# C through DRAM, four input banks and a new order of TensorE's work around a selective scan

**Profiler page.** How to read it: one execution, slowest core, us unless ns; L and a number is a source line. 1 busy time by engine, 2 the same in 40 slices (tenths; PEclk the granted TensorE clock), 3 DMA queues, 4 the chain that set the end, 5 groups by cost and what they waited for, 6 DMA issues and landing times.

```text
span 118.2 us, 1990 instructions; the slowest of 8 cores (114.3 to 118.2 us)
## 1 busy us (share of the span) xinstructions
PE 102.3 (87%) x734; PEld 83.8 (71%) x734; DVE 64.3 (54%) x138; ACT 62.0 (52%) x151; POOL 48.2 (41%) x65
## 2 busy tenths in 40 slices
PE   6889995699999999745997996993889999999991
PEld 5556884389779999532777995992779876676780
DVE  0017259964516589876298944049619328952401
ACT  2135869745008999992559751360296523342510
POOL 7000049928912975999999940025000010000000
PEclk9999999555579999999999999999999999999999
DMA  2999999999993000000000000000000000000001
GB/s 47 231 254 305 303 325 336 325 319 334 329 354 136 0 3 0 6 3 0 0 0 0 0 0 0 6 0 0 0 6 6 0 0 0 0 0 0 0 0 44
DMA packets 2760, 10.85 MB, mean 92 GB/s; under 512 B 440, under 2 KB 952, under 8 KB 2368
## 3 DMA queue, kind: packets, MB, share of 16 engines
q1 hardware_dynamic: 2448, 10.35, 27.5%
q10 hardware_dynamic: 304, 0.39, 1.2%
HBM read 10.61 MB, written 0.13 MB: 91 GB/s over the span
## 4 chain that ended last, share of the span: by engine, by line
PE 64%; ACT 9%; DVE 8%; POOL 7%; issue 5%; DMA 5%; DVEq 0%; POOLq 0%
PE ps L1158 10%; PE ps L983 6%; PE ps L1148 5%; DMA st_in<-in_start 5%; PE ps L1013 5%; ACT dA L486 3%; PE ps L1098 3%; POOL pb L354 3%; PE ps L1000 2%; PE ps L1030 2%; PE ps L1086 2%; DVE mxf L771 2%; PE ps L956 2%; PE ps L904 2%; PE ps L911 2%
## 5 line engine op out<-in xcount | busy, mean ns | idle before, releaser
L719 DVE TENSOR_TENSOR_SCAN hb<-dA,ps 128x512 f32<-128x512 f32 x15 | 17.9, 1213 | 10.4 <-PE ps L983 6.5
L983 PEld LDWEIGHTS ps<-diag,duT 128*128 128x128 f32 x96 | 15.0, 232 | 2.8 <-issue 1.5
L983 PE MATMUL ps<-diag,duT 128*128 128x128 f32 x96 | 15.8, 320 | 0.5 <-ACT duT L480 0.5
L354 POOL TENSOR_TENSOR pb<-hb,csb 128x256 f32<-128x256 f32 x15 | 10.9, 738 | 9.5 <-ACT csb L490 7.3
L1000 PE MATMUL ps<-pb,cst 128*128 128x256 f32 x32 | 10.8, 420 | 3.7 <-POOL pb L354 3.7
L486 ACT ACTIVATE dA<-dt_sb,negA 128x255 f32<-128x255 f32 x30 | 13.0, 502 | 0.0
L1158 PE MATMUL ps<-w13s,bT 128*128 128x352 f32 x40 | 12.6, 461 | 0.0
L1158 PEld LDWEIGHTS ps<-w13s,bT 128*128 128x128 f32 x40 | 7.4, 190 | 3.4
L1000 PEld LDWEIGHTS ps<-pb,cst 128*128 128x128 f32 x32 | 5.1, 197 | 5.3 <-POOL pb L354 5.0
L570 ACT ACTIVATE raw_gu<-ps,r_half 128x176 f32<-128x176 f32 x10 | 4.1, 408 | 8.3 <-PE ps L1158 8.3
L664 DVE SCALAR_TENSOR_TENSOR cv<-ps,st_in,cv 128x255 f32<-128x255 f32 (+2 forms) x6 | 2.8, 480 | 7.3 <-ACT cv L443 7.2
(11 more groups left out here) (235 smaller groups left out, 225.0 us busy)
## 6 DMA issues: line engine op xcount, KB each, us to landing
w13s<-in_w SPq DMA_DIRECT2D x2, 1760.0 KB, 21.4
w2s<-in_w SPq DMA_DIRECT2D x1, 1792.0 KB, 28.0
raw_gu<-in_w_gu SPq DMA_DIRECT2D x3, 512.0 KB, 10.8
raw_dn<-in_w_dn SPq DMA_DIRECT2D x1, 768.0 KB, 13.5
wo<-in_w_o SPq DMA_DIRECT2D x1, 512.0 KB, 14.1
con<-in_cons SPq DMA_DIRECT2D x1, 406.0 KB, 9.9
st_in<-in_start SPq DMA_DIRECT2D x1, 288.0 KB, 5.6
wkv<-in_w_kv SPq DMA_DIRECT2D x1, 256.0 KB, 7.0
```

The lines of the kernel that those rows point to most:

```text
L354: g.tensor_tensor(pb[:, n % 3], hb[:, n % 3, :, L - OWN:], c, ALU.mult).then_inc(sem["p"], 1)
L719: v.tensor_tensor_scan(flat(hb[:, n % 3]), flat(dA[:, n % 3]), ps[:, input_bank(n), :], 0.0, ALU.mult, ALU.add).then_inc(sem["h"], 1)
L983: mm = pe.matmul(to, duT[:, t, e * P:e * P + P], diag[:, t, DIAG.index(n), :], start=True, stop=True)
```

**Old kernel.**

| What | Value |
|---|---|
| time, 3 runs | 120.12, 122.39, 127.89 us (median 122.39) |
| profiled execution | 120.06 us, span of its slowest core 118.2 us (core 1) |
| spans of the eight cores | 114.3 to 118.2 us |
| busy, of 118.2 us | TensorE 102.3, VectorE 64.3, ScalarE 62.0, GpSimd 48.2 us |
| chain that ended last | TensorE 64%, ScalarE 9%, VectorE 8%, GpSimd 7% |
| first scan of state 0, last scan ends (core 1) | 22.1 us, 54.4 us |
| DMA engines | over 90% busy from about 3 to 35 us |

**Task.**

```python
dt = softplus(dt_proj(dt_low) + dt_proj_b)          # (256 channels, 256 positions)
A = -exp(A_log)                                     # (256 channels, 16 states)
def step(state, inp):
    d, b, c, u = inp
    state = state * exp(d[..., None] * A) + (d * u)[..., None] * b[:, None, :]
    return state, einsum('bdn,bn->bd', state, c)
y = (scan(step) + D * u) * silu(z)
k = layernorm_per_head(context @ Wk + bk)           # keys of the attention behind
```

**Patch.** C, 16 rows of 128 values, is copied from PSUM to SBUF, stored in DRAM, and read back by two transfers that each give every partition all rows (5 states, then 11). The loads that are not yet issued follow behind them on the same queue. The selection columns, the split of C into a high and a low part, the four spreads and their copies fall away; the two banks they used become a fourth input bank and a free one. On TensorE the key products move behind the step-size products, and the turning of du is split around the product of the query weights. The keys' squares, their variance and its inverse root, the skip term D*u and the value products move from behind the scan into it, and the rounding of piece 6 comes earlier.

```diff
# SyncE
-            for name, dst, src in (start, wkv, wkvd, wgu0, xz, cons, wq, wgu1, wgu2, wdn, xo, wo, wgate, w13a, w13b, w2): ...
+            for name, dst, src in (start, wgu0, wkv, wkvd, xz, cons, wq, wgu1): ...
+            s.wait_ge(sem["c_row"], 1)
+            s.dma_start(c_dram, c_row[:, :]).then_inc(sem["c_dram"], 16)
+            s.wait_ge(sem["c_dram"], 16)
+            for name, n0, n1 in (("csb_a", 0, C_FIRST), ("csb_b", C_FIRST, NS)):
+                rows = c_dram[n0:n1, :].rearrange("(a n) l -> a (n l)", a=1).to_broadcast([P, (n1 - n0) * OWN])
+                load(name, csb[:, n0:n1, :].rearrange("p n l -> p (n l)"), rows)
+            for name, dst, src in (wgu2, wdn, xo, wo, wgate, w13a, w13b, w2): ...
# GpSimd
-                    g.wait_ge(sem["cb_sb"], n // 4 + 1)
+                    loaded(g, "csb_a" if n < C_FIRST else "csb_b")
-                    yield T["scan"] + T["d"] * (10.4 + 1.5 * step) + 1
+                    yield T["scan"] + T["d"] * (7.4 + 1.5 * step) + 1
                     rounding_step(6, step)
# ScalarE
+                a.activation(c_row[:, :], ps[0:NS, CPB, L - OWN:L], ACT.Copy, scale=0.5).then_inc(sem["c_row"], 1)
-                    if n in SPREAD_READ:
-                        r = SPREAD_READ.index(n)
-                        a.wait_ge(sem["cb"], r + 1)
-                        a.activation(csb[:, 4 * r:4 * r + 4, :], ps[:, CB[r % 2], :]..., ACT.Copy).then_inc(sem["cb_sb"], 1)
-                yield T["scan"] + T["d"] * 14.6
+                yield T["scan"] + T["d"] * 6.8
                 a.wait_ge(sem["kc"], 1)
                 a.activation(flat(ksq[:, :, :]), ps[:, KB, :], ACT.Square).then_inc(sem["ksq"], 1)
+                yield T["scan"] + T["d"] * 11.1
+                (logarithm and exponential of the keys' variance, before behind the scan)
# TensorE
-            return (0, 1, 3)[(n - 1) % 3]
+            return (0, 1, 3, 4)[(n - 1) % 4]
+                keep_up(7, 4)
                 pe.wait_ge(sem["setup"], 1)
                 (step-size products, C and B products)
                 (key products: before, ahead of this wait)
+                (spread of B's first row)
+                turned_du(0)
                 (product of the query weights)
+                pe.wait_ge(sem["duT"], 1)
+                turned_du(1)
-                        if n >= 4:
-                            pe.wait_ge(sem["h"], n - 2)
+                        if n >= 5:
+                            pe.wait_ge(sem["h"], n - 3)
-                    if n in SPREAD:
-                        spread(SPREAD.index(n))
+                        if k == NS - 2:
+                            pe.wait_ge(sem["h"], NS - 2)
+                            (the value products, before behind the scan)
-                        if k == NS - 1:
-                            pe.matmul(ps[:, KC, :], cBD, flat(ksq), start=True, stop=True).then_inc(sem["kvar"], 1)
+                        if k == 9:
                             pe.wait_ge(sem["ud"], 2)
                             pe.matmul(ps[:, YB, 0:D], ident, flat(ud), start=False, stop=False)
```

More of the change, by code:

```diff
@@ L35 @@
 SCALED = tuple(n for n in range(1, NS) if n not in DIAG)
-SPREAD, SPREAD_READ = (1, 3, 5, 8), (2, 5, 9, 12)
+C_FIRST = 5
 YLAG = 3
-CROWS, B0, BCROWS = 48, 64, 80
+B0, BCROWS = 32, 48
 V_CW, V_CB, V_DTB, V_AL, V_D, V_GS, V_US, V_PAST, V_G, V_CUB = 0, 8, 10, 12, 44, 46, 52, 58, 59, 63
@@ L70 @@
 MAGS = 4
-MAG_BANK = {2: 7, 1: 4, 3: 5, 4: 4, 5: 5}
+MAG_BANK = {2: 5, 1: 7, 3: 5, 4: 7, 5: 5}
 SMALL = 4.158883083359672
@@ L175, in build @@
         bt = sb("bt", [P, T2, NS])
-        cstack = sb("cstack", [CROWS, OWN], F32R)
+        c_row = sb("c_row", [NS, OWN])
         bTs = sb("bTs", [BCROWS, L])
@@ L284, in build @@
         VAR1 = 2
-        VB = 0, 2
-        GU = 6, 7, 1, 3, 4, 5
-        DN = 0, 2
+        VB = 0, 4
+        GU = 6, 2, 1, 3, 7, 5
+        DN = 0, 4
         X2C = 1, 3
-        QB, VAR2, QV, VBB = 5, 4, 6, 7
+        QB, VAR2, QV, VBB = 5, 2, 6, 7
         PVB = 0, 1, 4, 5
@@ L301, in gate_up, with load @@
                 return f"wgu{i}", raw_gu[:, i * QW:i * QW + QW], w_gu[:, i * QW:i * QW + QW]
-            for name, dst, src in (("start", st_in[:, :], start), ("wkv", wkv[:, :], w_kv), ("wkvd", wkvd[:, :], w_kvd), gate_up(0),
-                                   ("xz", xzs[:, :, :], xz), ("cons", con[:, :], cons), ("wq", wqT[:, :, :], w_q), gate_up(1), gate_up(2),
-                                   ("wdn", raw_dn[:, :], w_dn), ("xo", xT[:, :, :], xo_in), ("wo", wo[:, :, :], w_o), ("wgate", wgate[:, :, :], w_gate),
+            def load(name, dst, src):
+                s.dma_start(dst, src).then_inc(came[name], 16)
+            for name, dst, src in (("start", st_in[:, :], start), gate_up(0), ("wkv", wkv[:, :], w_kv), ("wkvd", wkvd[:, :], w_kvd), ("xz", xzs[:, :, :], xz),
+                                   ("cons", con[:, :], cons), ("wq", wqT[:, :, :], w_q), gate_up(1)):
+                load(name, dst, src)
+            s.wait_ge(sem["c_row"], 1)
[4 more added lines that the diff above has]
+                load(name, csb[:, n0:n1, :].rearrange("p n l -> p (n l)"), rows)
+            for name, dst, src in (gate_up(2), ("wdn", raw_dn[:, :], w_dn), ("xo", xT[:, :, :], xo_in), ("wo", wo[:, :, :], w_o), ("wgate", wgate[:, :, :], w_gate),
                                    ("w13a", w13s[:, 0], w13[:, 0]), ("w13b", w13s[:, 1], w13[:, 1]), ("w2", w2s[:, :, :], w2)):
-                s.dma_start(dst, src).then_inc(came[name], 16)
+                load(name, dst, src)
             s.wait_ge(sem["xo"], 1)
@@ L338, in main @@
                 g.tensor_scalar(halfD[:, :], vec[:, V_D:V_D + 2], 0.5, None, ALU.mult).then_inc(sem["small"], 1)
+                rounding_step(0, 0)
+                rounding_step(0, 1)
                 for e in range(2):
@@ L448, in main @@
                 conv_tanh(0)
+                magnitude(0)
+                u_copy(0)
+                conv_tanh(1)
+                a.preload_act_table_set("natural_log_exp_and_others")
+                softplus_terms(0)
+                a.wait_ge(sem["c_ps"], 1)
+                a.activation(c_row[:, :], ps[0:NS, CPB, L - OWN:L], ACT.Copy, scale=0.5).then_inc(sem["c_row"], 1)
+                a.activation(bTs[B0:BCROWS, 0:P], ps[B0:BCROWS, CPB, 0:P], ACT.Copy, scale=vec[B0:BCROWS, V_PAST:V_PAST + 1]).then_inc(sem["bT_sb"], 1)
@@ L449, in main @@
+                a.activation(bTs[B0:BCROWS, P:L], ps[B0:BCROWS, CPB, P:L], ACT.Copy, scale=0.5).then_inc(sem["bT_sb"], 1)
+                u_copy(1)
+                softplus_terms(1)
                 al = vec[:, V_AL:V_AL + 2 * NS].rearrange("p (a n) -> p a n", a=2)
                 a.activation(negA[:, :, :], al, ACT.Exp).then_inc(sem["act_const"], 1)
+                a.wait_ge(sem["act_const"], 2)
+                a.activation(negA[:, :, :], negA[:, :, :], ACT.Copy, scale=-1.0).then_inc(sem["act_const"], 1)
@@ L451, in main @@
                 a.wait_ge(sem["act_const"], 3)
[L452 to L460, removed]
@@ L469, in main @@
[L469 to L474, removed]
-                a.wait_ge(sem["zeros"], 1)
[L476 to L480, removed]
@@ L481, in main @@
-                for n in range(1, NS):
+                a.wait_ge(sem["zeros"], 1)
+                first_decay(0)
+                turned_du(0)
+                first_decay(1)
+                raw_keys(0)
+                turned_du(1)
+                decays(1)
+                raw_keys(1)
+                for n in range(2, NS):
                     yield T["scan"] + T["d"] * n - 1
@@ L484, in main @@
                         a.wait_ge(sem["h"], n - 2)
-                    for e in range(2):
-                        a.activation(dA[:, n % 3, e, 1:L], dt_sb[:, e, 1:L], ACT.Exp, scale=negA[:, e, n:n + 1]).then_inc(sem["dA"], 1)
-                    if n in SPREAD_READ:
-                        r = SPREAD_READ.index(n)
-                        a.wait_ge(sem["cb"], r + 1)
-                        a.activation(csb[:, 4 * r:4 * r + 4, :], ps[:, CB[r % 2], :].rearrange("p (n l) -> p n l", n=4), ACT.Copy).then_inc(sem["cb_sb"], 1)
+                    decays(n)
                     if n + 3 in SCALED:
                         scaled(n + 3)
[L494 to L499, removed]
                 yield T["y"] + 1
@@ L574, in main, with first_decay, decays, turned_du @@
                             a.activation(hT[:, c0:c1, :].rearrange("p m q -> p (m q)"), ps[:, HTB[i % 2], 0:(c1 - c0) * P], ACT.Copy).then_inc(sem["hT"], 1)
+            def first_decay(e):
+                a.wait_ge(sem["dt"], e + 1)
+                a.activation(dA[:, 0, e, 1:L], dt_sb[:, e, 1:L], ACT.Exp, scale=negA[:, e, 0:1]).then_inc(sem["dA"], 1)
+            def decays(n):
+                for e in range(2):
+                    a.activation(dA[:, n % 3, e, 1:L], dt_sb[:, e, 1:L], ACT.Exp, scale=negA[:, e, n:n + 1]).then_inc(sem["dA"], 1)
+            def turned_du(e):
```

(116 more changed lines are left out.)

56 lines of the change are left out of this document (19 added, 37 removed).

**Effect.** Faster: a run takes 6.3% less time than it did.

The changed kernel takes 112.91 us (median of 4 runs, 112.67 to 113.72) against 121.81 us of the kernel before, run beside it (4 runs, 120.12 to 127.89). The ratio is 0.9368 with a 95% interval of 0.9257 to 0.9478. The profiled execution took 112.67 us, with a span of 110.9 us on its slowest core, core 3; the eight spans go from 104.9 to 110.9 us.

The account below looks back on a forecast made before the run. TensorE paces ahead of the scan; behind the first four states all engines near 1.5 us a state bound the gain. 1.2 + 4.7 + 1 + 1.5, some 8 us, less about 1.5: 6.5 off 120.1 gives 113.6 us, range 109.5 to 118.5.

Parts of the forecast that it names:

- The held clock and the removed spreads bring the fourth scan 6 us earlier; if the clock falls, 2 us: Start of the scan: first four scans finish about 6 us earlier, or 2 if the clock falls; weighted two to one, 4.7.
- The clock falls behind the gap that the key products' place leaves: Ahead of the scan: moving the key products fills a gap where TensorE idled, shortly after which its clock fell to 0.50.
- Step sizes 1.2 us earlier: Ahead of the scan: key products moved behind the step-size products take about 1.2 us off the chain of the profiled core.
- One microsecond over the rest of the scan: Scan behind its first four states: 1 us gained, with all engines near 1.5 us a state bounding the gain.
- 1.5 us behind the scan: End of the scan: key squares' product (1.02 us) and skip term go, GpSimd's rounding moves forward; 1.5 us gained.
- 1.5 us lost to colliding engines: No place named: about 1.5 us taken off the summed gain of some 8 us for engines that collide.
- The strongest other way: C comes late, the clock falls all the same: Run-up and scan: C read back late behind a running queue, clock falls, GpSimd holds up hidden-state buffers; 121 us, no separate chance.

**Why the prediction was right, and where its terms were wrong.**

The forecast was 113.6 us (109.5 to 118.5), faster; measured were 112.9 us and a ratio of 0.937. The direction and the places were right, the terms less so, and that the number came out so near is in part luck. The forecast took 6.5 us off the profiled execution's 120.1; between the medians of all runs the kernel won 8.9 us, between the profiled executions 7.4 and in the median core's span 7.0. Its terms were 8.4 us of gain and 1.5 of loss. The same stages, read from the traces, give about 9.7 us of gain (0.6 ahead of the scan, 5.1 up to the fourth state's scan, 0.6 over the rest of it, 3.1 from there to the gated output, 0.3 to the first norm) and 1.5 of loss; medians of stages don't add up to the median span exactly.

The main cause of the measured outcome is the start of the scan. The fourth state's scan means here the fourth behind state 0's. From state 0's first scan to it the median core took 12.0 us before and 6.9 after. TensorE's list is what paced that stretch: in it stood the inputs of four states, two spreads of C at 1.1 us each and a key product of 1.9 us (durations at 1.2 GHz), and every core ran much of it at that clock. The change both shortens the list and keeps the granted clock at 2.4 GHz (time at half clock between 14 and 36 us: 7.0 to 13.6 us before, at most 0.4 after). The second cause is the shorter path behind the scan: from the end of the last scan to the gated output 4.8 us before, 1.7 after. The kernel before with C through DRAM and TensorE's new order, but the old work behind the scan, had a median core of 111.5 us, halfway between the 115.0 of before and the 108.0 of after. ScalarE's and GpSimd's new order ahead of the scan is part of the second half too; no run takes it alone.

- *The held clock and the removed spreads bring the fourth scan 6 us earlier; if the clock falls, 2 us.* The first figure is near: 5.1 us in the median core, 6.2 between the two slowest. The second is the step that failed. With C sent through DRAM and TensorE's order left alone, the clock fell on every core and the stretch still went from 12.0 to 7.8 us, a gain of 4.2. With the new order alone, spreads kept, it went to 7.9. With both it was 7.3. So either part brings about four of the five microseconds, and the second adds half of one. The forecast treated the clock as worth 4 us on top of the spreads. That is so only while the spreads stand: in the kernel with the new order alone, cores where the clock fell took 2.4 to 5.5 us longer than others in the same execution. Once they are gone, a fall costs 0.5 to 0.9 us there in the median core. In these kernels it was also shorter, 3.5 to 8.4 us; why it ends sooner was not shown. The gain of 4.2 us holds both, the shorter list and the shorter fall.
- *The clock falls behind the gap that the key products' place leaves.* That was half of it. In the kernel with the new order alone TensorE still waited 1.5 us on six cores and 0.8 on two for VectorE's split of C, which the spreads needed, and the clock fell on three of the six. With C through DRAM and the old order it waited 1.4 us for the second half of du, and the clock fell on all eight. With both parts its longest wait there was 0.5 us, and between 14 and 36 us the clock was at half for 1.3 us on one core and not at all on seven. So the removed split of C helps to hold the clock, and not only the new order. That the gaps bring about the fall is inferred from these rows; no run changed a gap alone.
- *Step sizes 1.2 us earlier.* Read from one late core. In the median core the way to VectorE's first read of the step sizes went from 12.4 to 12.2 us and from there to the first scan from 6.6 to 6.3, about half a microsecond. On the slowest core of the changed kernel VectorE still waits 1.9 us for TensorE there.
- *One microsecond over the rest of the scan.* 0.6 us (19.4 to 18.8).
- *1.5 us behind the scan.* 3.1 us, twice the forecast, which counted the two products that move and little for GpSimd. GpSimd's product of the next to last state no longer waits behind a rounding step. The clock has a share: in the kernel before this stretch took 4.0 us on the four cores whose clock was whole between 36 and 60 us and 5.5 to 5.9 on the four where it fell. The kernel with both early parts but the old work behind the scan took 116.6 us, with 5.8 us from last scan to gated output, and the two forms with the work moved and the clock held early on, of four and of three banks, took 112.9 and 110.3.
- *1.5 us lost to colliding engines.* A loss of that size was there, but for another reason and at another place, so the term was right by luck. From the first norm to the end of the kernel the median core took 55.9 us before and 57.4 after, with nearly the same instructions: TensorE's clock now falls there on some cores, where in the profile of before it fell on none between 60 and 96 us. In the profile of after, the three cores without a fall between 50 and 90 us took 55.8 us there, the two that were at half for 3.2 us between 50 and 90 took 57.4, and the three with a fall between 60 and 96 us 58.8. The slowest core was one of these. A straight line through the 56 core records of the kernel before in the first sitting of experiments gives 0.43 us of span for each microsecond at half clock.
- *The strongest other way: C comes late, the clock falls all the same.* The first half happened. The store of C took 1.4 to 2.1 us and the first load 3.7 to 6.4 us, by core. On five of eight cores GpSimd waited for it; on cores 0 and 4 it waited 4.0 us and VectorE then 2.2 us for GpSimd, so that the fourth state's scan came after 8.2 and 8.3 us instead of 6.5. The second half did not, and no core ended near 121 us.

The wait of GpSimd on core 0 and what followed on VectorE, in the timelines of after:

```profile
22.47 0.73 POOL L363 TENSOR_TENSOR pb<-hb,csb 128x256 f32<-128x256 f32 x1 [3.96 <-DMA csb<-c_rows]
```

```profile
27.19 1.22 DVE L737 TENSOR_TENSOR_SCAN hb<-dA,ps 128x512 f32<-128x512 f32 x1 [2.21 <-POOL pb L363]
```

One cause of the loss behind the first norm can be read from the traces. Behind the gated output TensorE has little to do while the norm is computed, and before the change the value products stood there. Moved into the scan, they leave that place emptier. Busy time by window, from 2 us behind the gated output on, on core 1 of the kernel before and on core 1 of the changed one (the order of the columns is length, PE, PEld, DVE, ACT, POOL, granted clock, DMA share, GB/s):

```profile
60.40:62.40 2.00, 1.59 (x9) 1.12 (x8) 1.94 (x4) 1.38 (x4) 1.92 (x2) 1.00 0.00 0
62.40:66.40 4.00, 3.59 (x32) 3.62 (x33) 3.49 (x8) 3.74 (x10) 3.92 (x7) 1.00 0.00 0
```

```profile
48.80:50.80 2.00, 0.69 (x4) 0.50 (x4) 1.67 (x4) 1.77 (x4) 1.92 (x3) 1.00 0.00 0
50.80:54.80 4.00, 3.94 (x22) 3.98 (x23) 3.39 (x8) 2.84 (x6) 3.92 (x6) 0.62 0.00 0
```

In the changed kernel TensorE is busy for 0.7 of 2 us there on all cores, and on four of the eight the clock is low right behind; before it was busy for 1.6, and the clock was whole there on all eight. In the profiles of the kernels that keep the value products behind the scan (the new order alone, C through DRAM alone, both), one to three cores took more than 57 us from the first norm to the end; in those that move them, five to seven. No run put the value products back alone, so this cause is read and not tested.

The granted clock showed two levels in the stretches read, 0.50 and 1.00. On core 1 of the kernel before TensorE was busy for 0.84 us between 18 and 20 us and for 1.40 between 20 and 22, and the clock was 0.64 in the latter and 0.50 behind it. The Trainium skill's page "TensorE: Matmul & The Clock Gate", in its part on the clock gate, says that the half rate is the default and that activity releases it. The changed kernel with and without the key products and the filling agrees with the second half, as less work brought the fall back on six of eight cores; but with the new order alone, core 4 was at half clock for 13.6 us of a stretch of 22 in which TensorE was busy for 20.0, so activity did not bring the clock back soon. That half rate is the default no run here shows.

What stays open: why a fall ends sooner without the spreads, what the value products alone do to the clock behind the gated output, and why on some cores the clock falls again in the attention. These were seen and not tested.

**What to carry to other kernels.**

Before a clock is given a price, ask how much TensorE work stands on the path while it is low. Two cures for one stall (a shorter list, a faster clock) are not added: price the second with the first in place. Work taken off the tail between two dependent phases was kept more surely here than work taken out of a phase where four engines are near balance. Look also at what a moved piece of work did where it stood: the value products filled a place where TensorE had little else to do, and behind that place the clock now falls on half of the cores. And with eight cores, judge an experiment by the median core's span and its stretches besides the time, since one core's fall of the clock can hide a microsecond or two.

**What the runs showed of the hardware.**

- The same list of matmuls, on different cores of one execution, took from state 0's scan to the fourth behind it 7.9 us with the clock held and 13.4 with it fallen; the clock stayed at half for 13.6 us on the latter, although TensorE ran without a gap from its scan inputs on.
- After one and the same wait of 1.5 us in TensorE's list the clock fell on three cores and held on three others of the same execution.
- Taking 2 us of TensorE work and four filling products away lowered its clock on six cores (3.5 to 7.0 us at half between 14 and 36 us; with them at most 0.4).
- Storing 8 KB to DRAM took 1.39 us to landing on core 3 (up to 2.1 on others), and a load of 320 KB that repeats rows on all partitions 4.80 us (3.7 to 6.4), although the DMA engines stood at a share of 0.01 between 15 and 16 us, just before the store began. The Trainium skill's page "DMA: Bandwidth & Descriptors", in its section on the anatomy of one DMA, puts some 2.0 us of fixed cost on a transfer issued by software; the store on core 3, on a hardware queue, lies below that.
